# Local attention on one core: inverse norms by logarithm and exponential on ScalarE, queries scaled on GpSimd, the weighed product moved beside the scores, whole heads in one product in first tiles

## The chip, the cores and the metric

The kernel runs on one core of one Trainium2 chip. The core has five engines that work in parallel, each through its own list of instructions in order: TensorE (PE, matrix products; its weight loads are listed as PEld), VectorE (DVE), ScalarE (ACT), GpSimd (POOL), and SyncE (SP), which issues the transfers. They wait for each other on semaphores. The metric is the device time of one execution in microseconds (us); the kernel before took 1667.08 us, the median of 3 runs (1666.07 to 1667.32).

## The reference

```python
x = x + layernorm(random_feature_attention(layernorm(x)))      # stage A, 16 heads of 8
x = x + layernorm(ffn_block(layernorm(x)))                      # two layers of _layer
def _layer(x, ...):                                             # 8 heads of 64, window 64
    h = shift_token(x)                                          # half the columns from the row before
    q, k, v = split(h @ wqkv)
    q = l2norm(q) * qs;  k = l2norm(k) * ksc                    # per row and head
    q, k = rotary_xpos(q, k)
    o = local_attention(q, k, v)       # each 64-row window sees itself and the window before it
    x = x + o @ wo
    h = shift_token(x);  h = layernorm(h) * lg + lb
    a, g = split(h @ w1 + b1)
    return x + (a * gelu(g)) @ w2 + b2
```
There are 32 sequences of 256 rows and 128 columns, and all is float32. l2norm divides by the root of the sum of squares, bounded below at 1e-12.

## The kernel before

The program goes through five stages in time: stage A (the first attention), then for each of the two layers the local attention (stage T) and the gated feed-forward (stage F). The change lies in stage T, whose functions are t_pe, t_act, t_dve and t_pool, one list for each engine.

Stage T cuts the 8192 rows into 64 tiles of 128 rows, two for each sequence (X.t is 0 for the first tile and 1 for the second). It is a software pipeline written out by hand. In a slot each engine runs its list once, every step of the list on a tile of its own age: `Tile(l, i, p, s, lag)` with lag 0 is the tile that enters in this slot, lag 4 the one that leaves. A layer has 68 slots, for 64 tiles and four slots of drain; in slots 4 to 63, 60 of the 68, every step of the list has a tile. Slots 8 to 59 are a hardware loop (t_slots), the rest is straight code. Nothing but the order of each list and the semaphores sets the order of the work.

The steps of a tile, with the names that the trace shows:
- turn_h transposes the input `hs` into PSUM, turned_h (ACT) copies it to `hT`; project_q, project_k and project_v are products with `wqkv_s` (128x512 each).
- rotate_q, add_q, swapped_k, straight_k and add_k (DVE) apply the rotary tables: `m1q`, `m2q`, their sum `qrot`; `m1k`, `m2k`, their sum `ka`. squares_q and squares_k (ACT) square the projections into `sq`.
- sums (DVE) reduces `sq` to `ss`, 16 sums of squares a row (8 heads of q, 8 of k). power (POOL) bounds `ss` and raises it to -1/2: `rr`. norm_k (POOL) multiplies `ka` by its part of `rr`: `krot`. The queries aren't scaled; their factor enters the exponentials.
- turn_q and turn_k transpose `qrot` and `krot`, turned_q (DVE) and turned_k (ACT) copy them out to `qT`, `kT`; scores adds the masks (four bf16 products) and 32 products of queries and keys.
- peak (DVE) takes each head's maximum `mx` from PSUM; minus_peak multiplies it by -1 and by `rr` to `nb`; exps (ACT) runs two groups of four exponentials over 128x128 (heads even and odd) with bias `nb`, scale `rr` and row sums `ls`.
- inverse (DVE) takes 1/`ls`, share (POOL) multiplies the probabilities `pr` by it; turn_even and turn_odd transpose them, ACT copies them to `pT`; weigh is the product with the values `vt` (a window's earlier half from `ve` in second tiles, brought by a transfer early_values); weighed (ACT) copies to `oT`; out_project multiplies by `wo_s`, residual (DVE) adds `yt` into `yn`.

Of the kernel before, what the change touches and what calls it, by code (L numbers as in the profile page):

```python
# [31 lines left out]
TINY = 2.0 ** -60  # L32
LN_EXP, GELU = "natural_log_exp_and_others", "gelu_and_others"


def rotary_tables(tokens):
# [11 lines left out]
    tabs = [np.cos(fr) * sc * 8.0, sign * np.sin(fr) * sc * 8.0, np.cos(fr) / sc, sign * np.sin(fr) / sc]  # L48
    out = np.stack(tabs).astype(np.float32)
# [34 lines left out]
def build(nc, x, w_qkv, w_out, b_out, rf, wqkv, q_scale, k_scale, wo, ln_g, ln_b, w1, b1, w2, b2, out,  # L84
# [17 lines left out]
    with ExitStack() as ctx:  # L102
# [181 lines left out]
        def sa(name, shape, dt=F32):  # L284
# [77 lines left out]
        mx = sb("mx", [P, 2 * UH])  # L362
# [441 lines left out]
        def t_pool(pool, l, i, p, s):  # L804

            def power(X):
                if not X.live:
                    return
                r = 2 * X.p + X.t
                pool.wait_ge(T["ss"], X.x + 1)  # L810
                apart(pool)
# [23 lines left out]
            power(Tile(l, i, p, s, 1))  # L835
# [20 lines left out]
        def t_act(act, l, i, p, s):  # L856
# [50 lines left out]
            def exps(X, e):  # L907
# [4 lines left out]
                for j in range(UH):  # L912
                    h = 2 * j + e
# [3 lines left out]
                a.then_inc(T[("pe", "po")[e]], 1)  # L917

# [7 lines left out]

            turned_h(Tile(l, i, p, s, 0))
            weighed(Tile(l, i, p, s, 4))
# [7 lines left out]
            values(Tile(l, i, p, s, 1))  # L936

        def t_dve(dve, l, i, p, s):
# [8 lines left out]
            def sums(X):  # L947
# [4 lines left out]
                until(dve, T["rr"], X.x - 3)  # L952
# [673 lines left out]
```

## Time and profile before

| What | Value |
|---|---|
| three runs, median (lowest to highest) | 1667.08 us (1666.07 to 1667.32) |
| the profiled execution's own time, and its span | 1664.15 us, 1662.4 us |
| busy: PE, DVE, ACT, POOL | 1586.0, 1445.4, 1250.6, 1168.7 us |
| share of the span: PE, DVE, ACT, POOL | 95%, 87%, 75%, 70% |
| granted TensorE clock, mean | 0.994 of full speed |

Busy times are means over all stages. The ends of matrix products are modelled, so 95% busy does not say that PE is at its peak. From a row of the timeline to the next on the same engine is the time that the first really took of that engine, as instructions overlap at their ends; the durations shown are longer.

### The profile page before, as it was taken

What the parts mean: (1) busy time and instruction counts of PE and PEld (TensorE: products, weight loads), DVE (VectorE), ACT (ScalarE), POOL (GpSimd) and SP (SyncE); (2) the same over time, 40 slices, a digit from 0 to 9 for tenths busy, and PEclk for the clock granted to TensorE, in tenths of its full rate; (3) what the DMA queues carried; (4) which work ended last, traced back from release to release, by engine and by line L of the source; (5) the groups of instructions that cost most, each with busy time, mean ns of one, the idle gap of its engine ahead of it and who ended that gap; (6) DMA issues with size and microseconds to landing.
All of it is one profiled execution on the core that took longest, in us unless ns stands there. A gap on an engine that the chain in (4) does not pass through costs nothing. (4 is left out here: it accounts for less than half of the span.)

```text
span 1662.4 us, 54648 instructions
## 1 busy us (share of the span) xinstructions
PE 1586.0 (95%) x18117; PEld 1094.6 (66%) x18117; DVE 1445.4 (87%) x3252; ACT 1250.6 (75%) x3556; POOL 1168.7 (70%) x1145
## 2 busy tenths in 40 slices
PE   6999999699999999999989989999999999998997
PEld 4666666367767777677756646777677776775664
DVE  4899999899999999999877769999999999996996
ACT  4888888489999999999932239999999999994221
POOL 2798988787777777777732237777777777774664
PEclk9999999999999999999999999999999999999999
DMA  3322221111111111111233311111111111113442
GB/s 115 77 63 63 63 59 51 52 43 45 38 44 35 44 35 44 37 42 44 53 83 95 88 42 36 43 43 39 44 35 44 35 44 36 43 44 83 122 126 83
DMA packets 201098, 93.80 MB, mean 56 GB/s; under 512 B 82578, under 2 KB 192060, under 8 KB 201020
## 3 DMA queue, kind: packets, MB, share of 16 engines
q1 hardware_dynamic: 201020, 92.80, 21.2%
q8 instruction: 44, 0.72, 0.2%
q14 instruction: 34, 0.28, 0.1%
HBM read 50.74 MB, written 25.23 MB: 46 GB/s over the span
## 5 line engine op out<-in xcount | busy, mean ns | idle before, releaser
L914 ACT ACTIVATE pr<-banks,nb,rr 128x128 f32<-128x128 f32 x1024 | 454.0, 457 | 22.3 <-DVE nb L983 18.5
L815 POOL TENSOR_TENSOR rr<-ss,half_neg 128x16 f32<-128x16 f32 x128 | 374.5, 2926 | 19.0 <-POOL ss L812 17.0
L832 POOL TENSOR_TENSOR pr<-pr,rl 128x512 f32<-128x512 f32 x256 | 266.5, 1042 | 99.4 <-DVE rl L945 99.4
L1290 ACT ACTIVATE f_g<-banks,b_s 128x512 f32<-128x512 f32 (+1 forms) x96 | 65.8, 685 | 202.3 <-PE banks L1374 193.1
L953 DVE TENSOR_REDUCE ss<-sq 128x16 f32<-128x1024 f32 x128 | 156.1, 1220 | 70.7 <-ACT sq L863 58.5
L914 ACT ACTIVATION_READ_ACCUMULATOR pr<-banks,nb,rr 128x1 f32 x1024 | 209.2, 204 | 0.0
L961 DVE TENSOR_REDUCE mx<-banks 128x8 f32<-128x1024 f32 x128 | 155.5, 1215 | 6.2 <-PE banks L1096 6.2
L823 POOL TENSOR_TENSOR krot<-ka,rr 128x512 f32<-128x512 f32 x128 | 134.3, 1049 | 22.0 <-POOL rr L815 11.6
L1042 PE MATMUL banks<-ident,pr 128*128 128x128 f32 x1024 | 140.4, 280 | 5.9 <-POOL pr L832 5.9
L1164 PE MATMUL banks<-pT,vt 128*64 128x64 f32 x3072 | 137.4, 224 | 0.0
L1147 PE MATMUL banks<-wo_s,oT 128*128 128x128 f32 x1024 | 136.3, 276 | 0.1
L1113 PE MATMUL banks<-wqkv_s,hT 128*128 128x512 f32 x256 | 131.7, 596 | 4.4 <-ACT hT L870 4.4
L1054 PE MATMUL banks<-wqkv_s,hT 128*128 128x512 f32 x256 | 132.8, 601 | 0.0
L1096 PE MATMUL banks<-kT,qT 64*64 64x128 f32 x2048 | 132.7, 269 | 0.0
L1136 PE MATMUL banks<-wqkv_s,hT 128*128 128x512 f32 x256 | 131.6, 596 | 0.0
L1042 PEld LDWEIGHTS banks<-ident,pr 128*128 128x128 f32 x1024 | 109.6, 141 | 28.3 <-issue 21.7
L1147 PEld LDWEIGHTS banks<-wo_s,oT 128*128 128x128 f32 x1024 | 125.3, 193 | 0.4 <-ACT oT L884 0.3
L969 DVE TENSOR_TENSOR ka<-m1k,m2k 128x512 f32<-128x512 f32 x128 | 122.5, 957 | 0.1
L1164 PEld LDWEIGHTS banks<-pT,vt 128*64 128x64 f32 x3072 | 117.3, 138 | 7.8 <-issue 0.3
L1096 PEld LDWEIGHTS banks<-kT,qT 64*64 64x64 f32 x2048 | 118.8, 133 | 0.0
L812 POOL TENSOR_SCALAR ss<-ss 128x16 f32<-128x16 f32 x128 | 32.5, 254 | 120.7 <-DVE ss L953 120.6
L905 ACT COPY pT<-banks 128x512 f32<-128x512 f32 x128 | 75.1, 586 | 56.2 <-PE banks L1042 56.2
(125 smaller groups left out, 4111.0 us busy)
## 6 DMA issues: line engine op xcount, KB each, us to landing
ve<-vt SPq DMA_DIRECT2D x128, 128.0 KB, 2.2
hs<-y_d SPq DMA_DIRECT2D x128, 64.0 KB, 2.0
yt<-y_d SPq DMA_DIRECT2D x64, 128.0 KB, 2.1
y_d<-yn SPq DMA_DIRECT2D x64, 128.0 KB, 2.0
f_h<-y_d SPq DMA_DIRECT2D x128, 64.0 KB, 2.0
f_y<-y_d SPq DMA_DIRECT2D x64, 128.0 KB, 2.2
xa<-in_L_attn_x SPq DMA_DIRECT2D x32, 128.0 KB, 2.1
xr<-in_L_attn_x SPq DMA_DIRECT2D x32, 128.0 KB, 2.4
```

The lines of the kernel that those rows point to most:

```text
L815: nc.gpsimd.tensor_tensor(rr[:, r, :], ss[:, r, :], half_neg[:], ALU.pow).then_inc(T["rr"], 1)
L823: nc.gpsimd.tensor_tensor(krot[:, X.t, :].rearrange("p (h d) -> p h d", d=DH), ka[:, X.t, :].rearrange("p (h d) -> p h d", d=DH), rr[:, 2 ...
L832: nc.gpsimd.tensor_tensor(pr[:, e], pr[:, e], rl[:, e].unsqueeze(2).broadcast_to([P, UH, P]), ALU.mult).then_inc(T[("ne", "no")[e]], 1)
L914: a = nc.scalar.activation(pr[:, e, j, :], bank[e][:, j * P:(j + 1) * P], ACT.Exp, bias=nb[:, X.t, UH * e + j:UH * e + j + 1], scale=rr[:, ...
L953: nc.vector.tensor_reduce(ss[:, 2 * X.p + X.t, :], sq[:].rearrange("p (h d) -> p h d", d=DH), AX.X, ALU.add).then_inc(T["ss"], 1)
L961: nc.vector.tensor_reduce(mx[:], psA[0].rearrange("p (j k) -> p j k", k=P), AX.X, ALU.max).then_inc(T["mx"], 1)
L1042: m = nc.tensor.transpose(b[:, j * P:(j + 1) * P], src[:, j * P:(j + 1) * P], ident[:])
L1054: nc.tensor.matmul(v_bank(X)[:], hT[:, X.t, :], wqkv_s[:, l, 2 * INNER:], start=True, stop=True).then_inc(T["v_ps"], 1)
L1096: m = nc.tensor.matmul(o, q, own, start=False, stop=True, skip_group_check=True)
L1113: nc.tensor.matmul(q_bank(X)[:], hT[:, X.t, :], wqkv_s[:, l, 0:INNER], start=True, stop=True).then_inc(T["q_ps"], 1)
L1147: m = nc.tensor.matmul(bank[5][:, 0:D], oT[:, X.t, c, :], wo_s[:, l, c, :], start=(c == 0), stop=(c == 3))
L1164: m = nc.tensor.matmul(bank[4][64 * e:64 * e + 64, j * P + 64 * w:j * P + 64 * w + 64], vt[:, X.p, X.t, h, :] if w else early, pT[:, e, j, ...
```

## The change

It does five things, all in stage T.
1. power on GpSimd is gone. bounded (DVE) bounds `ss`, logarithm (ACT) takes the logarithm of it (times 2^20) into `rr`, and root (ACT) the exponential of -1/2 times that. The factor 2^-10 that this leaves is made good in the rotary tables (RAISE).
2. norm_q (GpSimd) multiplies the queries by their part of `rr` in place, and turn_q waits for it (semaphore qn). So the exponentials have no scale operand from memory any more, and minus_peak is gone: peak writes the negated maximum to `nb`.
3. In first tiles weigh takes a head's 128 rows in one product, 8 products in place of 16. (Both windows read the tile's own values, and probabilities outside the window are zero.)
4. weigh moves from tile age 3 to 4 and project_v from 1 to 2, both ahead of the scores in the slot; out_project stands between project_q and project_k; values (ACT) follows.
5. On DVE add_q goes from age 1 to 0 and sums from age 1, at the head of the slot, to age 0, at its end; residual stands after rotate_q, and the second inverse ahead of add_k. On ACT weighed and values head the slot.

```diff
+RAISE = 2.0 ** 20
+    tabs = [t * RAISE ** 0.5 for t in tabs]
...
         def t_pool(pool, l, i, p, s):
-            def power(X):
...
-                nc.gpsimd.tensor_scalar(ss[:, r, :], ss[:, r, :], 1e-24, None, ALU.max).then_inc(T["ssm"], 1)
-                pool.wait_ge(T["ssm"], X.x + 1)
-                until(pool, T["po"], X.x - 3)
-                nc.gpsimd.tensor_tensor(rr[:, r, :], ss[:, r, :], half_neg[:], ALU.pow).then_inc(T["rr"], 1)
+            def norm_q(X):
...
+                pool.wait_ge(T["qrot"], X.x + 1)
+                pool.wait_ge(T["rr"], X.x + 1)
+                q = qrot[:, X.t, :].rearrange("p (h d) -> p h d", d=DH)
+                nc.gpsimd.tensor_tensor(q, q, rr[:, 2 * X.p + X.t, 0:HEADS].unsqueeze(2).broadcast_to([P, HEADS, DH]),
+                                        ALU.mult).then_inc(T["qn"], 1)
...
-            power(Tile(l, i, p, s, 1))
+            norm_q(Tile(l, i, p, s, 1))
...
         def t_act(act, l, i, p, s):
...
-                                             bias=nb[:, X.t, UH * e + j:UH * e + j + 1],
-                                             scale=rr[:, 2 * X.p + X.t, h:h + 1], accum_out=ls[:, e, j:j + 1])
+                                             bias=nb[:, X.t, UH * e + j:UH * e + j + 1], accum_out=ls[:, e, j:j + 1])
...
+            def logarithm(X):
...
+                act.wait_ge(T["ssm"], X.x + 1)
+                until(act, T["krot"], X.x - 3)
+                nc.scalar.activation(rr[:, r, :], ss[:, r, :], ACT.Ln, scale=RAISE).then_inc(T["lg"], 1)
+
+            def root(X):
...
+                act.wait_ge(T["lg"], X.x + 1)
+                nc.scalar.activation(rr[:, r, :], rr[:, r, :], ACT.Exp, scale=-0.5).then_inc(T["rr"], 1)
...
         def t_dve(dve, l, i, p, s):
...
-                nc.vector.tensor_reduce(mx[:], psA[0].rearrange("p (j k) -> p j k", k=P), AX.X, ALU.max
-                                        ).then_inc(T["mx"], 1)
+                nc.vector.tensor_reduce(nb[:, X.t], psA[0].rearrange("p (j k) -> p j k", k=P), AX.X, ALU.max,
+                                        negate=True).then_inc(T["nb"], 1)
...
+            def bounded(X):
...
+                dve.wait_ge(T["ss"], X.x + 1)
+                nc.vector.tensor_scalar(ss[:, r, :], ss[:, r, :], 1e-24, None, ALU.max).then_inc(T["ssm"], 1)
...
         def t_pe(pe, l, i, p, s):
...
-                pe.wait_ge(T["qrot"], X.x + 1)
+                pe.wait_ge(T["qn"], X.x + 1)
...
+                if X.t == 0:
+                    for j in range(UH):
                         for e in range(2):
+                            m = nc.tensor.matmul(bank[4][64 * e:64 * e + 64, j * P:(j + 1) * P],
+                                                 vt[:, X.p, 0, 2 * j + e, :], pT[:, e, j, :], start=True, stop=True)
...
             turn_h(Tile(l, i, p, s, 0))
+            project_v(Tile(l, i, p, s, 2))
+            weigh(Tile(l, i, p, s, 4))
             scores(Tile(l, i, p, s, 2))
...
-            weigh(Tile(l, i, p, s, 3))
             turn_k(Tile(l, i, p, s, 1))
-            project_v(Tile(l, i, p, s, 1))
```

On VectorE, around the border between two slots of the loop, the rows before are these (ss is the sums of squares, nb the exponentials' bias, ka and krot the keys, m1q and m2q the rotated queries' halves).
```order
L969 TENSOR_TENSOR ka<-m1k,m2k 128x512 [waits T_krot,T_km]
L945 RECIPROCAL rl<-ls 128x4 [waits T_no,T_po]
L387 REGISTER_ALU [waits T_ks,T_qs]
L953 TENSOR_REDUCE ss<-sq 128x16 [waits T_rr]
L961 TENSOR_REDUCE mx<-banks 128x8 [waits T_nb,T_s_ps]
L983 SCALAR_TENSOR_TENSOR nb<-mx,rr 128x8 [waits T_po,T_mx]
L976 TENSOR_TENSOR qrot<-m1q,m2q 128x512 [waits T_qT_ps,T_qm]
```
At the same border the changed kernel has these.
```order
L959 RECIPROCAL rl<-ls 128x4 [waits T_no,T_po]
L983 TENSOR_TENSOR ka<-m1k,m2k 128x512 [waits T_krot,T_km]
L388 REGISTER_ALU [waits T_ks,T_qs]
L967 TENSOR_REDUCE ss<-sq 128x16 [waits T_lg]
L997 TENSOR_SCALAR ss<-ss 128x16 [waits T_ss]
L975 TENSOR_REDUCE nb<-banks 128x8 [waits T_po,T_s_ps]
```
The second inverse has gone ahead of add_k, the bound of ss stands between the sums and the peak, and the small step that made nb is out.

On ScalarE, from the end of a slot (kT, then the squares of k) to the first exponential of the next, the rows before are these.
```order
L924 COPY kT<-banks 128x4x128 [waits T_s_ps,T_kT_ps]
L863 ACTIVATE sq<-banks 128x512 [waits T_ss,T_km]
L877 COPY vt<-banks 128x512 [waits T_o_ps,T_v_ps]
L868 REGISTER_ALU
L870 COPY hT<-banks 128x128 [waits T_v_ps,T_hT_ps]
L884 COPY oT<-banks 128x512 [waits T_w_ps,T_o_ps]
L905 COPY pT<-banks 128x512 [waits T_o_ps,T_pe_ps]
L891 COPY pT<-banks 128x512 [waits T_o_ps,T_po_ps]
L914 ACTIVATE pr,ls<-banks,nb,rr 128x128 [waits T_pe_ps,T_nb]
```
In the changed kernel they are these.
```order
L936 COPY kT<-banks 128x4x128 [waits T_s_ps,T_kT_ps]
L862 ACTIVATE sq<-banks 128x512 [waits T_ss,T_km]
L883 COPY oT<-banks 128x512 [waits T_w_ps,T_o_ps]
L876 COPY vt<-banks 128x512 [waits T_o_ps,T_v_ps]
L867 REGISTER_ALU
L869 COPY hT<-banks 128x128 [waits T_v_ps,T_hT_ps]
L388 REGISTER_ALU [waits T_ssm]
L922 ACTIVATE rr<-ss 128x16 [waits T_krot]
L929 ACTIVATE rr<-rr 128x16 [waits T_lg]
L904 COPY pT<-banks 128x512 [waits T_o_ps,T_pe_ps]
L890 COPY pT<-banks 128x512 [waits T_o_ps,T_po_ps]
L912 ACTIVATE pr,ls<-banks,nb 128x128 [waits T_pe_ps,T_nb]
```
The logarithm and the root stand between hT and the two copies of pT, the exponentials read one operand less, and oT and vt now come before hT.

On TensorE, from the product for k to the end of the slot's list, the rows before are these (first tile; qrot and krot are the rotated queries and keys, hs the input, REGISTER_ALU and ISA rows compute or pass semaphore values).
```order
L1136 MATMUL banks<-wqkv_s,hT 128x512 [waits T_v]
L1042 MATMUL banks<-ident,qrot 128x128 [waits T_pTe,T_qrot]
L1042 MATMUL banks<-ident,qrot 128x128 x3
L387 REGISTER_ALU [waits T_oT]
L1147 MATMUL banks<-wo_s,oT 128x128 [waits T_hT]
L1147 MATMUL banks<-wo_s,oT 128x128 x3
L1164 MATMUL banks<-pT,vt 64x64 [waits T_oT,T_pTo,T_pTe]
L1164 MATMUL banks<-pT,vt 64x64 x15
L1042 MATMUL banks<-ident,krot 128x128 [waits T_pTo,T_krot]
L1042 MATMUL banks<-ident,krot 128x128 x3
L1054 MATMUL banks<-wqkv_s,hT 128x512 [waits T_qs]
```
In the changed kernel, from the same product over the border of the slot, they are these.
```order
L1147 MATMUL banks<-wqkv_s,hT 128x512 [waits T_v]
L1053 MATMUL banks<-ident,qrot 128x128 [waits T_pTe,T_qn]
L1053 MATMUL banks<-ident,qrot 128x128 x3
L1053 MATMUL banks<-ident,krot 128x128 [waits T_pTo,T_krot]
L1053 MATMUL banks<-ident,krot 128x128 x3
L1071 ISA
L388 ISA [waits T_h_in1]
L1075 MATMUL banks<-ident,hs 128x128 [waits T_yn]
L1065 MATMUL banks<-wqkv_s,hT 128x512 [waits T_qs]
L1173 MATMUL banks<-pT,vt 64x128 [waits T_oT,T_pTo,T_pTe]
L1173 MATMUL banks<-pT,vt 64x128 x7
L1096 MATMUL banks<-masks,ident_b 64x512 [waits T_po,T_qT,T_kT]
```
weigh and project_v (vt, hT) have gone behind the transposition of the next tile's input and stand right ahead of the scores; turn_k follows turn_q with nothing between.

## Rows read from the trace of the kernel before

**Rows 1.** Stretch of stage T: busy us of PE, PEld, DVE, ACT, POOL (instructions), granted clock.
```profile
500.00:600.00 100.00, 98.52 (x1228) 70.57 (x1227) 91.78 (x162) 91.29 (x298) 77.15 (x63) 1.00 0.16 39
```
**Rows 2.** Line 961 (peak, once a slot) in layer two's loop: shortest/median/longest ns, first and last start.
```profile
L961 DVE TENSOR_REDUCE mx<-banks x59: 1212/1215/1216, 1016.5 to 1487.4; 128x8 f32<-128x1024 f32 x59
```
**Rows 3.** Timeline of one slot on DVE and ACT: start, duration, instruction, [idle before <-releaser].
```profile
617.32 1.22 DVE L953 TENSOR_REDUCE ss<-sq 128x16 f32<-128x1024 f32 x1 [0.53 <-ACT sq L863]
618.46 1.21 DVE L961 TENSOR_REDUCE mx<-banks 128x8 f32<-128x1024 f32 x1
619.71 0.17 DVE L983 SCALAR_TENSOR_TENSOR nb<-mx,rr 128x8 f32<-128x8 f32 x1
...
619.91 0.46 ACT L914 ACTIVATE pr<-banks,nb,rr 128x128 f32<-128x128 f32 x1 [0.16 <-DVE nb L983]
...
621.90 0.60 ACT L898 ACTIVATE sq<-banks 128x512 f32<-128x512 f32 x1
622.40 0.45 ACT L914 ACTIVATE pr<-banks,nb,rr 128x128 f32<-128x128 f32 x1
...
624.16 0.59 ACT L924 COPY kT<-banks 128x512 f32<-128x512 f32 x1
624.64 0.60 ACT L863 ACTIVATE sq<-banks 128x512 f32<-128x512 f32 x1
...
625.43 1.22 DVE L953 TENSOR_REDUCE ss<-sq 128x16 f32<-128x1024 f32 x1 [0.46 <-ACT sq L863]
```
**Rows 4.** Timeline of POOL in the same slot.
```profile
619.15 2.92 POOL L815 TENSOR_TENSOR rr<-ss,half_neg 128x16 f32<-128x16 f32 x1 [0.16 <-POOL ss L812]
622.29 1.04 POOL L823 TENSOR_TENSOR krot<-ka,rr 128x512 f32<-128x512 f32 x1 [0.22 <-POOL rr L815]
```
**Rows 5.** Timeline of PE in the same slot, and weigh of the next.
```profile
616.77 0.41 PE L1085 MATMUL banks<-masks,ident_b 64*64 64x512 bf16 x4
...
618.91 1.02 PE L1113 MATMUL banks<-wqkv_s,hT 128*128 128x512 f32 x2
...
622.06 1.15 PE L1164 MATMUL banks<-pT,vt 128*64 128x64 f32 x32
623.39 0.66 PE L1042 MATMUL banks<-ident,krot 128*128 128x128 f32 x4 [0.18 <-POOL krot L823]
...
624.95 0.41 PE L1085 MATMUL banks<-masks,ident_b 64*64 64x512 bf16 x4
...
630.24 0.34 PE L1164 MATMUL banks<-pT,ve 128*64 128x64 f32 x4
...
631.10 0.29 PE L1164 MATMUL banks<-pT,vt 128*64 128x64 f32 x4
```
**Rows 6.** Groups of ACT instructions by line and shape: count, busy us, mean ns.
```profile
L914 ACT ACTIVATE pr<-banks,nb,rr 128x128 f32<-128x128 f32 x1024 | 454.0, 457 | 22.3 <-DVE nb L983 18.5
...
L898 ACT ACTIVATE sq<-banks 128x512 f32<-128x512 f32 x128 | 76.5, 597 | 30.3 <-DVE m2q L742 17.6
...
L1290 ACT ACTIVATE f_g<-banks,b_s 128x512 f32<-128x512 f32 x64 | 44.0, 687 | 75.0 <-PE banks L1374 65.8 <-DVE f_u L1327 9.2
L870 ACT COPY hT<-banks 128x128 f32<-128x128 f32 x128 | 39.5, 309 | 1.1 <-PE banks L1064 1.0
```
**Rows 7.** add_k (ka) by line; then timelines of POOL and DVE where a product overlaps it.
```profile
L969 DVE TENSOR_TENSOR ka<-m1k,m2k 128x512 f32<-128x512 f32 x128 | 122.5, 957 | 0.1
...
329.49 1.04 POOL L832 TENSOR_TENSOR pr<-pr,rl 128x512 f32<-128x512 f32 x1
...
329.61 1.47 DVE L969 TENSOR_TENSOR ka<-m1k,m2k 128x512 f32<-128x512 f32 x1
...
986.53 0.68 DVE L969 TENSOR_TENSOR ka<-m1k,m2k 128x512 f32<-128x512 f32 x1
...
986.67 1.44 POOL L823 TENSOR_TENSOR krot<-ka,rr 128x512 f32<-128x512 f32 x1
```
**Rows 8.** Timeline of PE in the first slots of layer one: first turn_k.
```profile
312.00 1.11 PE L1042 MATMUL banks<-ident,krot 128*128 128x128 f32 x4 [3.57 <-POOL krot L823]
```

More of the change, by code:

```diff
@@ L925, in turned_k @@
                                ).then_inc(T["kT"], 1)
+            weighed(Tile(l, i, p, s, 4))
+            values(Tile(l, i, p, s, 2))
             turned_h(Tile(l, i, p, s, 0))
-            weighed(Tile(l, i, p, s, 4))
+            logarithm(Tile(l, i, p, s, 1))
+            root(Tile(l, i, p, s, 1))
             turned_even(Tile(l, i, p, s, 3))
@@ L951, in sums @@
                 dve.wait_ge(T["ks"], X.x + 1)
-                until(dve, T["rr"], X.x - 3)
+                until(dve, T["lg"], X.x - 3)
                 nc.vector.tensor_reduce(ss[:, 2 * X.p + X.t, :], sq[:].rearrange("p (h d) -> p h d", d=DH), AX.X,
@@ L976, in add_q @@
                 nc.vector.tensor_tensor(qrot[:, X.t, :], m1q[:], m2q[:], ALU.add).then_inc(T["qrot"], 1)
-            def minus_peak(X):
+            def bounded(X):
                 if not X.live:
                     return
-                dve.wait_ge(T["mx"], X.x + 1)
-                until(dve, T["po"], X.x - 1)
-                nc.vector.scalar_tensor_tensor(
-                    out=nb[:, X.t].rearrange("p (e j) -> p e j", e=2), in0=mx[:].rearrange("p (e j) -> p e j", e=2),
-                    scalar=-1.0, in1=rr[:, 2 * X.p + X.t, 0:HEADS].rearrange("p (j e) -> p e j", e=2),
-                    op0=ALU.mult, op1=ALU.mult).then_inc(T["nb"], 1)
+                r = 2 * X.p + X.t
+                dve.wait_ge(T["ss"], X.x + 1)
+                nc.vector.tensor_scalar(ss[:, r, :], ss[:, r, :], 1e-24, None, ALU.max).then_inc(T["ssm"], 1)
             def turned_q(X):
@@ L1023, in straight_k @@
                 straight(nc.vector, k_bank(X), m1k[:], l, 2, X.t).then_inc(T["km"], 1)
-            sums(Tile(l, i, p, s, 1))
+            bounded(Tile(l, i, p, s, 1))
             peak(Tile(l, i, p, s, 2))
-            minus_peak(Tile(l, i, p, s, 2))
-            add_q(Tile(l, i, p, s, 1))
             rotate_q(Tile(l, i, p, s, 0))
+            residual(Tile(l, i, p, s, 4))
+            add_q(Tile(l, i, p, s, 0))
             swapped_k(Tile(l, i, p, s, 0))
@@ L1032, in t_dve @@
             straight_k(Tile(l, i, p, s, 0))
-            residual(Tile(l, i, p, s, 4))
             turned_q(Tile(l, i, p, s, 1))
+            inverse(Tile(l, i, p, s, 2), 1)
             add_k(Tile(l, i, p, s, 0))
-            inverse(Tile(l, i, p, s, 2), 1)
+            sums(Tile(l, i, p, s, 0))
         def t_pe(pe, l, i, p, s):
@@ L1158, in weigh @@
                     pe.wait_ge(T[f"ve{X.p}"], 32 * half_count(X.n))
-                for j in range(UH):
-                    for w in range(2):
+                if X.t == 0:
+                    for j in range(UH):
                         for e in range(2):
-                            h = 2 * j + e
-                            early = vt[:, X.p, 0, h, :] if X.t == 0 else ve[:, X.p, h, :]
-                            m = nc.tensor.matmul(bank[4][64 * e:64 * e + 64, j * P + 64 * w:j * P + 64 * w + 64],
-                                                 vt[:, X.p, X.t, h, :] if w else early,
-                                                 pT[:, e, j, 64 * w:64 * w + 64], start=True, stop=True)
+                            m = nc.tensor.matmul(bank[4][64 * e:64 * e + 64, j * P:(j + 1) * P],
+                                                 vt[:, X.p, 0, 2 * j + e, :], pT[:, e, j, :], start=True, stop=True)
+                else:
+                    for j in range(UH):
+                        for w in range(2):
+                            for e in range(2):
+                                h = 2 * j + e
+                                m = nc.tensor.matmul(bank[4][64 * e:64 * e + 64, j * P + 64 * w:j * P + 64 * w + 64],
+                                                     vt[:, X.p, 1, h, :] if w else ve[:, X.p, h, :],
+                                                     pT[:, e, j, 64 * w:64 * w + 64], start=True, stop=True)
                 m.then_inc(T["o_ps"], 1)
@@ L1180, in t_pe @@
             project_q(Tile(l, i, p, s, 0))
+            out_project(Tile(l, i, p, s, 4))
             project_k(Tile(l, i, p, s, 0))
             turn_q(Tile(l, i, p, s, 1))
[L1183 to L1184 removed]
             turn_k(Tile(l, i, p, s, 1))
[L1186 removed]
         def t_slots(eng, slot, ahead, behind):
```

15 lines of the change are left out of this document (7 added, 8 removed), and 2 rows, old and new, of the table T.

## Prediction

> **What bounds the kernel now.** I read the busy time of a stretch of stage T first [rows 1]. No engine of the four is far from full: in 100 us PE is busy 98.52, DVE 91.78, ACT 91.29, POOL 77.15. So no share of busy time names the limit; it has to come from one slot.
>
> How long is a slot? peak runs once in each. From the first to the last of 59 starts there are 58 slots in 470.9 us [rows 2], so 8.12 us. Busy shares times 8.12 give each engine's work in a slot: DVE 7.45 us, ACT 7.41, POOL 6.26.
>
> The timeline of one slot shows what closes it [rows 3]. DVE starts sums at 617.32, and starts it again at 625.43 after an idle 0.46 that squares_k on ACT ends. Between them lies a ring through DVE and ACT: sums 1.14 to the start of peak, peak 1.25, minus_peak 0.20, four exponentials 1.99 (with a short wait for m2q in it), squares_q 0.50, four exponentials 1.76, turned_k 0.48, squares_k and its signal 0.79: together 8.11, the whole slot.
>
> A second ring is as long. sums also starts power, whose pow takes 2.92 us on POOL, then norm_k 1.04 [rows 4], and only then can PE turn krot (623.39) [rows 5], from which turned_k (624.16) and squares_k follow. turned_k could have started no earlier for either reason.
>
> PE is the third. weigh starts at 622.06 and needs 0.98 (in the next slot its last four start at 631.10, 0.86 after its first, and four more take 0.12), but turn_k starts 1.33 after it. So PE waited 0.35 of the 8.18 from masks to masks, and its own work is 7.83 [rows 5].
>
> **The change part by part.**
>
> *Scale operand.* Each of the eight exponentials of a slot loses an operand read from memory. The trace has no exponential of this shape without it. Bounds: a 128x512 function with a bias from memory takes 687 ns, one without 597, so 90 per operand; a 128x128 copy without either takes 309 and the exponential with two takes 457, so 74 each [rows 6]. I take 90, from instructions of one shape that differ in the operand: 8 x 0.09 = 0.72 us of ACT; at 74, 0.59. Below both is zero, if the read-out of the row sums behind each exponential sets its pace and not the exponential; that is a rival.
> The Trainium skill, "ScalarE: Activation LUTs", section "What ACT_TABLE_LOAD costs", says that each such pointer operand adds about 93 ns. By it the saving would be 0.74.
>
> *Power to ACT.* POOL loses pow and the bound ahead of it and gains norm_q, a product of norm_k's shape at 1.04 [rows 4]: its work falls to about 4.1, and it is not a bound. ACT gains two functions of 16 columns. From 512 columns at 597 and 128 at 309 [rows 6], a column costs 0.75 ns, so 16 columns 225 ns. The root must wait until the logarithm has landed (0.25), and takes 0.12 until the next start, since 512-wide functions overlap the next by that much (0.60 long, 0.48 apart [rows 3]). That is 0.37 more on ACT; a bound from above is two of 309, 0.62. Both functions are in the table set that stage T already loads, as stage A alternates them, so I count no table load. ACT's work becomes 7.41 - 0.72 + 0.37, about 7.1.
>
> *DVE.* minus_peak (0.17) [rows 3] goes, bounded comes, also on a tiny tile; I give it the same 0.17. Moved steps keep their cost. DVE's work stays at 7.45 or below.
>
> *The rings after.* The first is now: squares_k and signal 0.79, sums 1.22 and landing 0.04, bounded 0.17 and signal 0.03, logarithm 0.25, root 0.12, two copies of pT 0.96, four exponentials 1.76 - 0.36, squares_q 0.50, four more 1.40, turned_k 0.48: 7.36 [rows 3]. It goes through the logarithm and not through peak, which takes at most 0.17 + 1.25 = 1.42 from the start of bounded; the copies of pT take 1.53 by the sum above. At the lower operand price it is 7.49. The second ring has lost pow: rr is there about 0.6 after bounded, norm_q and norm_k follow in 2.1, while PE needs krot only after two projections and out_project. So both rings fall well under PE's 7.83.
>
> *PE.* What it waits for in the new order: project_q needs hT, which ACT copies behind oT and vt, so 0.48 + 0.48 + 0.31 [rows 3, 6], 1.3 us, after weigh has landed. Between weigh and project_q PE has the scores and eight transposes, which now take from 616.77 to 618.91, 2.14 us [rows 5]. So there are 0.8 to spare, less the landing of weigh. If that cover were gone, each 0.1 of it would cost 12 us over 120 slots. turn_q and turn_k come later still. The scores wait for kT and qT of the slot before, which have a slack of the same size. So PE should run without waiting.
> weigh in first tiles has half the products at twice the columns. Streamed columns are the same (32 x 64 and 16 x 128), so the lower bound is no gain; if the count of products set its time, half of 0.98, 0.49. Two of them run beside each other before and after, so I stay near the columns and take 0.05 for every second slot.
> The slot becomes 7.83 - 0.025, 7.80.
>
> *Sum.* 60 full slots in each of two layers: 120 x (8.12 - 7.80) = 38 us. The first slots of a layer are a chain and not a stream: PE waits 3.57 for the first krot [rows 8]. There 3.2 of power become about 0.7, and norm_q adds 1.04 ahead of norm_k, 1.5 saved; with later waits of the kind and shorter exponentials in the last slots I take 3 a layer (0 to 5), 6 in all. The profiled execution took 1664.15, so 1664 - 44 = 1620; the runs' median lies 2.9 above it, so **1623**.
>
> **The rivals.**
>
> *The exponentials don't get shorter* (the read-out sets their pace). The first ring is then 7.36 + 0.72 = 8.08, above PE: 120 x 0.04 + 6 = 11 saved, 1656. For it speaks that each exponential is followed by a read-out; against it the 90 ns of the other lines. Chance 0.07.
>
> *DVE and POOL block each other, and it gets slower.* Where a product on POOL had just begun, add_k took 1.47 in place of 0.68; where add_k had begun first, the product took 1.44 in place of 1.04 [rows 7]. POOL now has four such products in a slot, not three, and both adds may fall into them. If both start behind a product each time, DVE has 2 x 0.79 more: 7.18 (7.45 less the 0.27 that add_k loses on average now, 0.957 against 0.68) + 1.58 = 8.76, 0.64 over the slot of now, and 1667 + 77 - 6 = 1738. It decides from 8.12 - 7.18 = 0.94 lost in a slot. Against it: the second inverse stands right ahead of add_k, and POOL's share must get the inverse's signal first, so add_k starts ahead of it; add_q comes when norm_k should be done. Chance 0.08. With one add held, DVE is at 7.97: 120 x 0.15 + 6 saved, 1643, chance 0.03.
> The Trainium skill, "GPSIMD Engine Reference", section "8. Key points", says that POOL shares its SBUF interfaces with VectorE, with contention where an instruction of DVE has two SBUF inputs, which add_q and add_k have and the products on PSUM haven't. It agrees with [rows 7], and whoever goes by it alone would expect this rival's time.
>
> *It does not do what it says.* POOL's pow may hang on nothing once the ACT ring is equally long, and a new wait on PE (hT behind weigh and oT) may hold the slot at 8.12: 1667, chance 0.05.
>
> *More than that*: weigh halves in first tiles (60 x 0.44) and the first slots give 5 a layer: 1623 - 26 - 4 = 1593, chance 0.04.
>
> **How the numbers follow.** My forecast has 0.73, and its own range is 1608 to 1638, 0.125 us a slot up or down. The range 1604 to 1652 leaves out the slower case, no change, half of the unshortened exponentials and the last case, 0.2 in all. About 0.2%, 3 us, is what can be told from no change here. Faster: 0.73 + 0.07 + 0.03 + 0.04 = 0.87; same 0.05; slower 0.08.
>
> **What would show it.** In the profile after: exponentials near 0.37 us and 0.35 apart; starts of peak 7.8 apart; DVE idle ahead of peak or rotate_q; no wait of turn_k for krot in the loop; PE back to back over the border of the slot. Exponentials still at 0.45, add_k or add_q above 1 us, or PE idle ahead of project_q or the scores would each show a step wrong. What would make it wrong altogether is a wait between lists that I placed with slack and that has none.

## The result

The changed kernel took 1611.81 us (median of 4 runs, 1611.58 to 1611.90), the kernel before 1666.95 (median of 4 runs, 1666.07 to 1667.32): a ratio of 0.967 with an interval of 0.9653 to 0.9686, 55.1 us less. The forecast was 1623 us and faster, with 1608 to 1638 as its own range. The profiled execution of the changed kernel took 1611.8 us with a span of 1610.0; before, the two were 1664.15 and 1662.4, so the profiles differ by 52.4.

### The profile after

The stretch of stage T that [rows 1] shows for the kernel before, in the same columns:
```profile
500.00:600.00 100.00, 100.00 (x1169) 72.32 (x1165) 91.64 (x168) 91.55 (x338) 57.82 (x52) 1.00 0.17 42
```
PE has gone from 98.52 to 100.00 of 100 us. DVE and ACT are at their old shares, but of a shorter slot. Its length comes from peak, now at line 975, in the same way as in [rows 2]:
```profile
L975 DVE TENSOR_REDUCE nb<-banks x58: 1221/1225/1226, 1002.1 to 1443.5; 128x8 f32<-128x1024 f32 x58
```
That is 57 slots in 441.4 us, 7.744 us each, against 8.12 before. So DVE's work in a slot is 0.9164 x 7.744 = 7.10 us, ACT's 7.09, POOL's 4.48.

The share of the engines in the chain that ended last, from the page, names PE:
```profile
PE 88%; POOL 4%; issue 3%; DVE 3%; ACT 1%; DMA 0%; SPq 0%; POOLq 0%; DVEq 0%; ACTq 0%
```
The timeline of PE over one slot answers to [rows 5] (start, duration, instruction):
```profile
601.12 0.41 PE L1096 MATMUL banks<-masks,ident_b 64*64 64x512 bf16 x4
...
602.34 1.09 PE L1053 MATMUL banks<-ident,pr 128*128 128x128 f32 x8
603.27 1.02 PE L1124 MATMUL banks<-wqkv_s,hT 128*128 128x512 f32 x2
604.13 1.05 PE L1158 MATMUL banks<-wo_s,oT 128*128 128x128 f32 x8
605.02 1.02 PE L1147 MATMUL banks<-wqkv_s,hT 128*128 128x512 f32 x2
605.88 0.60 PE L1053 MATMUL banks<-ident,qrot 128*128 128x128 f32 x4
606.32 0.60 PE L1053 MATMUL banks<-ident,krot 128*128 128x128 f32 x4
606.75 0.27 PE L1075 MATMUL banks<-ident,hs 128*128 128x128 f32 x1
606.86 1.02 PE L1065 MATMUL banks<-wqkv_s,hT 128*128 128x512 f32 x2
607.82 1.09 PE L1173 MATMUL banks<-pT,vt 128*64 128x128 f32 x16
608.84 0.41 PE L1096 MATMUL banks<-masks,ident_b 64*64 64x512 bf16 x4
```
No row has an idle time behind it: neither turn_k nor any other step waits, and the border of the slot (from project_v over weigh to the masks) is closed. The others now wait for PE. In the timeline of ACT, DVE and POOL (which answers to [rows 3, 4]) the brackets name it:
```profile
601.24 0.59 ACT L883 COPY oT<-banks 128x512 f32<-128x512 f32 x1 [0.39 <-PE banks L1180]
...
602.20 0.28 ACT L869 COPY hT<-banks 128x128 f32<-128x128 f32 x1
...
602.63 0.22 ACT L922 ACTIVATE rr<-ss 128x16 f32<-128x16 f32 x1
602.88 0.22 ACT L929 ACTIVATE rr<-rr 128x16 f32<-128x16 f32 x1
603.03 0.59 ACT L904 COPY pT<-banks 128x512 f32<-128x512 f32 x1
...
604.33 0.69 DVE L747 TENSOR_TENSOR m1q<-banks,ltab 128x512 f32<-128x512 f32 x1 [0.62 <-PE banks L1124]
...
606.14 0.36 ACT L912 ACTIVATE pr<-banks,nb 128x128 f32<-128x128 f32 x1
...
607.17 0.38 ACT L912 ACTIVATE pr<-banks,nb 128x128 f32<-128x128 f32 x1
...
608.27 0.66 DVE L983 TENSOR_TENSOR ka<-m1k,m2k 128x512 f32<-128x512 f32 x1
608.44 1.40 POOL L831 TENSOR_TENSOR pr<-pr,rl 128x512 f32<-128x512 f32 x1 [0.22 <-DVE rl L959]
```
The copy of oT waits 0.39 us for weigh, the first rotation of q 0.62 for project_q. Logarithm and root take 0.25 and 0.15 to the next start. From the first of four exponentials to the last there are 1.03 us, 0.343 from start to start. add_k takes 0.66 us with a product of POOL beside it; it is the product that takes 1.40 in place of 1.04.

The groups by line, for [rows 6, 7]:
```profile
L912 ACT ACTIVATE pr<-banks,nb 128x128 f32<-128x128 f32 x1024 | 364.0, 380 | 2.8 <-DVE nb L975 2.8
...
L983 DVE TENSOR_TENSOR ka<-m1k,m2k 128x512 f32<-128x512 f32 x128 | 84.6, 661 | 0.1
```
An exponential takes 380 ns where it took 457, add_k 661 where it took 957 on the mean.

**Where the 52.4 us of the profiles came from.** 120 full slots at 8.119 (470.9 us over 58 slots [rows 2]) less 7.744, 0.375 each, give 45.0 us; the remaining 7.4 lie in the first and last slots and between the layers. (The starts of peak in layer two show some of it: the first two are 7.05 us apart where it was 8.01, the last two 6.72 where it was 7.58.)

### The profile page after: what moved, and what is told of

The parts are those of the page before. It is cut to its first block, busy times and chain, and to the rows that moved or that the text cites. A ratio compares the mean times of both kernels' runs of the same rounds, so it can differ in the third digit from the quotient of the medians.

```text
span 1610.0 us, 52601 instructions
## 1 busy us (share of the span) xinstructions
PE 1554.9 (97%) x17093; PEld 1079.9 (67%) x17093; DVE 1405.9 (87%) x3252; ACT 1208.5 (75%) x3812; POOL 939.6 (58%) x1017
## 4 chain that ended last, share of the span: by engine, by line
PE 88%; POOL 4%; issue 3%; DVE 3%; ACT 1%; DMA 0%; SPq 0%; POOLq 0%; DVEq 0%; ACTq 0%
PE banks L1053 14%; PE banks L1065 7%; PE banks L1158 7%; PE banks L1124 6%; PE banks L1147 6%; PE banks L1390 5%; PE banks L1405 5%; PE banks L1395 5%; PE banks L1180 4%; PE banks L1173 4%; PE banks L1115 3%; PE banks L1107 3%; PE banks L1096 3%; PE banks L622 2%; PE banks L580 2%
## 5 line engine op out<-in xcount | busy, mean ns | idle before, releaser
L831 POOL TENSOR_TENSOR pr<-pr,rl 128x512 f32<-128x512 f32 x256 | 310.7, 1214 | 274.3 <-DVE rl L959 274.3
L912 ACT ACTIVATE pr<-banks,nb 128x128 f32<-128x128 f32 x1024 | 364.0, 380 | 2.8 <-DVE nb L975 2.8
L813 POOL TENSOR_TENSOR qrot<-qrot,rr 128x512 f32<-128x512 f32 x128 | 133.5, 1043 | 155.9 <-ACT rr L929 155.9
L912 ACT ACTIVATION_READ_ACCUMULATOR pr<-banks,nb 128x1 f32 x1024 | 224.3, 219 | 0.0
L975 DVE TENSOR_REDUCE nb<-banks 128x8 f32<-128x1024 f32 x128 | 156.7, 1224 | 5.9 <-PE banks L1107 5.5
L747 DVE TENSOR_TENSOR m1q<-banks,ltab 128x512 f32<-128x512 f32 x128 | 88.5, 691 | 73.5 <-PE banks L1124 73.5
L883 ACT COPY oT<-banks 128x512 f32<-128x512 f32 x128 | 75.2, 587 | 52.9 <-PE banks L1180 31.0
L1053 PEld LDWEIGHTS banks<-ident,qrot 128*128 128x128 f32 x512 | 63.4, 141 | 72.9 <-issue 63.6
L1390 PE MATMUL banks<-f_hT,w_s 128*128 128x512 f32 (+1 forms) x192 | 100.9, 607 | 1.6 <-DVE f_hT L1332 1.5
L1405 PEld LDWEIGHTS banks<-w_s,f_u 128*128 128x128 f32 (+1 forms) x768 | 90.5, 191 | 17.4 <-issue 12.2
```

Source lines behind the costliest of these rows:

```text
L831: nc.gpsimd.tensor_tensor(pr[:, e], pr[:, e], rl[:, e].unsqueeze(2).broadcast_to([P, UH, P]), ALU.mult).then_inc(T[("ne", "no")[e]], 1)
L975: nc.vector.tensor_reduce(nb[:, X.t], psA[0].rearrange("p (j k) -> p j k", k=P), AX.X, ALU.max, negate=True).then_inc(T["nb"], 1)
L1053: m = nc.tensor.transpose(b[:, j * P:(j + 1) * P], src[:, j * P:(j + 1) * P], ident[:])
L1390: nc.tensor.matmul(bank[2 + c % 2][0:w, :], w1_s[:, l, HID + c * P:HID + c * P + w], f_hT[:, p, :], start=True, stop=True).then_inc(G["g_p ...
L1405: j = nc.tensor.matmul(bank[6 + p][:, t * P:(t + 1) * P], f_u[0:HW[c], p, c, t * P:(t + 1) * P], w2_s[0:HW[c], l, c, :], start=(c == 0), s ...
```

## The experiments

Theory A says: the two rings through ACT and POOL have fallen below PE's work, PE sets the slot now, and each part of the change is worth what it takes off the longest of the three. The main rival, B, says that the gain is the sum of work taken off the engines, wherever it lies, or comes from the new order alone. Each run was timed beside the kernel before on its chip, which took 1666.87 us beside the first four told here, 1665.83 beside the next three and 1666.84 beside the last. The slot lengths below are those of peak in layer two, as above.

### The scale operand alone

The exponentials of the changed kernel read a scale from memory again, a column of ones.
```diff
+            nc.gpsimd.memset(one_s[:], 1.0).then_inc(set_c, 1)
...
+        one_s = sb("one_s", [P, 1])
...
-                                             bias=nb[:, X.t, UH * e + j:UH * e + j + 1], accum_out=ls[:, e, j:j + 1])
+                                             bias=nb[:, X.t, UH * e + j:UH * e + j + 1], scale=one_s[:, 0:1],
+                                             accum_out=ls[:, e, j:j + 1])
```


> The changed kernel with a scale operand from memory (a column of ones) put back on the eight exponentials, nothing else. Theory A (after the change PE's own work sets the slot at 7.75 us, and the ring through sums, bounded, logarithm, exponentials and squares of k is only some 0.3 below it): the exponentials go from 0.38 to about 0.46 us, the ring grows by 8 x 0.09 = 0.72 to about 8.15, it takes over, and the slot grows by 0.4: 120 x 0.4 = 48 us, about 1660. Rival B (ACT has room, the operand was never in a binding ring): slot 7.75 as before, within 5 us of 1612. Rival C (the read-out of the sums sets the pace of the exponentials): durations and time unchanged.

Measured: 1661.08 us (1660.46 to 1663.3), ratio 0.9967 (0.9956 to 0.9978). Nearly the whole gain is gone. The slot is 8.10 us (59 slots in 477.6). The share of busy time, in the columns of [rows 1]:
```profile
500.00:600.00 100.00, 98.70 (x1151) 70.17 (x1153) 88.98 (x161) 92.86 (x322) 55.56 (x50) 1.00 0.16 39
```
PE is no longer full. A piece of the timelines of DVE and ACT shows add_k, what DVE and ACT wait for now, and the distance of the exponentials:
```profile
606.91 0.68 DVE L986 TENSOR_TENSOR ka<-m1k,m2k 128x512 f32<-128x512 f32 x1
...
607.94 1.22 DVE L970 TENSOR_REDUCE ss<-sq 128x16 f32<-128x1024 f32 x1 [0.36 <-ACT sq L864]
...
609.40 0.22 ACT L925 ACTIVATE rr<-ss 128x16 f32<-128x16 f32 x1 [0.52 <-DVE ss L1000]
...
610.72 0.47 ACT L914 ACTIVATE pr<-banks,nb,one_s 128x128 f32<-128x128 f32 x1
...
612.03 0.48 ACT L914 ACTIVATE pr<-banks,nb,one_s 128x128 f32<-128x128 f32 x1
```
ACT no longer waits for PE but for the bounded sums, the sums wait for squares_k on ACT, and in the chain that ended last ACT has 41% and PE 29%. Four exponentials span 1.31 us from the first start to the last, 0.437 each, against 0.343 without the operand: 93 ns for it. The Trainium skill, "ScalarE: Activation LUTs", section "What ACT_TABLE_LOAD costs", gives about 93 ns for such a pointer operand; the trace agrees. Eight of them add 0.75, but the slot grew from 7.74 to 8.10, by 0.36 only. As it is the ring through sums, logarithm and exponentials that closes the slot here, it stood 0.39 below PE before the operand came back, at about 7.35. Against B: pow, minus_peak and half of weigh's products in first tiles were still gone and the new order was in place, and yet 6 us of 55 were left. It also decides on another source of gain that the rows suggest: add_k, which a product of POOL had stretched to 957 ns on the mean, takes 0.68 us here as well, so those 0.3 us a slot do not make the gain by themselves.

### Pow on GpSimd again

Logarithm and root are out of the changed kernel; POOL takes the power ahead of norm_q, and the factor in the tables is out too.
```diff
-    tabs = [t * RAISE ** 0.5 for t in tabs]
...
+                nc.gpsimd.tensor_tensor(rr[:, r, :], ss[:, r, :], half_neg[:], ALU.pow).then_inc(T["rr"], 1)
...
+            power(Tile(l, i, p, s, 1))
             norm_q(Tile(l, i, p, s, 1))
...
-            logarithm(Tile(l, i, p, s, 1))
-            root(Tile(l, i, p, s, 1))
```


> The changed kernel with the inverse root made by pow on GpSimd again (one 128x16 pow in place of the two functions on ACT), the order and all else as changed. Theory A (two rings were equally long before, and pow's had to go too): the ring sums 1.25, bounded 0.2, pow 2.95, norm_q 1.05, norm_k 1.05, turn_k 0.6, turned_k 0.5, squares_k and signal 0.8 is about 8.5, so the slot goes to 8.4 to 8.7 and the time to 1690 to 1725, with PE waiting for krot in every slot. Rival B (GpSimd has room, 58% busy, and pow was hidden): GpSimd fuller, the time within 5 us of 1612.

Measured: 1792.9 us (1792.38 to 1794.57), ratio 1.0756 (1.0739 to 1.0772): slower, as A said, but by far more than its numbers. The slot is 9.12 us (63 in 574.4). POOL's timeline over a slot, with the row of PE that waits for it:
```profile
603.42 2.90 POOL L811 TENSOR_TENSOR rr<-ss,half_neg 128x16 f32<-128x16 f32 x1 [1.08 <-DVE ss L1002]
606.46 1.04 POOL L819 TENSOR_TENSOR qrot<-qrot,rr 128x512 f32<-128x512 f32 x1
607.46 1.49 POOL L828 TENSOR_TENSOR krot<-ka,rr 128x512 f32<-128x512 f32 x1
608.92 2.56 POOL L837 TENSOR_TENSOR pr<-pr,rl 128x512 f32<-128x512 f32 x2
...
609.01 0.66 PE L1058 MATMUL banks<-ident,krot 128*128 128x128 f32 x4 [0.80 <-POOL krot L828]
```
It is the second ring of the prediction with norm_q in it, as the expectation had it (1.00 for its 1.05). turn_k waits for norm_k, the squares and the sums for turn_k, and pow waits 1.08 for the bounded sums. What the expectation had too low is mostly norm_k: it falls together with add_q on DVE and takes 1.49 in place of 1.04, and turn_k starts 1.55 after it, where the sum of 8.4 had 1.05. From start to start POOL's own work is 3.04 + 1.00 + 1.46 and 2.56 for the shares, 8.06, so with these overlaps POOL by itself would be above PE's 7.74. The move to ScalarE is a condition of the gain: with the other parts of the change in place, pow on POOL costs 181 us.

### More work on TensorE

turn_h transposes its tile three times in place of once.
```diff
+                nc.tensor.transpose(bank[5][:, 0:P], hs[:, X.p, X.t, :], ident[:])
+                nc.tensor.transpose(bank[5][:, 0:P], hs[:, X.p, X.t, :], ident[:])
                 nc.tensor.transpose(bank[5][:, 0:P], hs[:, X.p, X.t, :], ident[:]).then_inc(T["hT_ps"], 1)
```


> The changed kernel with the transposition of the input done three times in place of once (same result), so PE alone has about 0.22 us more work in a slot. Theory A (PE's own work sets the slot): the slot grows by all of it, 128 x 0.22 = 28 us less a little in the first and last slots: 1634 to 1642. Rival B (a ring through ACT and DVE sets it, PE only looks full): within 5 us of 1612.

Measured: 1637.22 us (1636.13 to 1637.54), ratio 0.9821 (0.9806 to 0.9836): 25.4 more than the changed kernel. PE's timeline shows 0.11 us for each transposition:
```profile
607.24 0.27 PE L1075 MATMUL banks<-ident,hs 128*128 128x128 f32 x1
607.35 0.27 PE L1076 MATMUL banks<-ident,hs 128*128 128x128 f32 x1
607.46 0.27 PE L1077 MATMUL banks<-ident,hs 128*128 128x128 f32 x1
607.57 1.02 PE L1065 MATMUL banks<-wqkv_s,hT 128*128 128x512 f32 x2
```
Two more a slot are 0.22, and the slot grew from 7.744 to 7.96 (58 in 461.7 us): every nanosecond of PE is on the path. This shows the middle part of A by itself.

### Whole heads, taken out of the changed kernel

In first tiles weigh does 16 products of 64 rows again.
```diff
-                        for e in range(2):
-                            m = nc.tensor.matmul(bank[4][64 * e:64 * e + 64, j * P:(j + 1) * P],
-                                                 vt[:, X.p, 0, 2 * j + e, :], pT[:, e, j, :], start=True, stop=True)
+                        for w in range(2):
+                            for e in range(2):
+                                m = nc.tensor.matmul(bank[4][64 * e:64 * e + 64, j * P + 64 * w:j * P + 64 * w + 64],
+                                                     vt[:, X.p, 0, 2 * j + e, :],
+                                                     pT[:, e, j, 64 * w:64 * w + 64], start=True, stop=True)
```


> The changed kernel with weigh in first tiles in 16 products of 64 columns again. Theory A (PE sets the slot, so what a whole-head product saves is saved in full; the trace after shows 1.02 against 1.08 us): 64 x 0.06 = 4 us more, about 1616. Rival B (the count of products sets the time of weigh): 64 x 0.49 = 31 us more. Rival C (PE does not bind): no difference.

Measured: 1617.46 us (1615.63 to 1618.51), ratio 0.9704 (0.969 to 0.9717), 5.6 above the changed kernel; by the spans, 1614.2 against 1610.0, it is 4.2. weigh of a first tile in PE's timeline:
```profile
607.39 1.15 PE L1174 MATMUL banks<-pT,vt 128*64 128x64 f32 x32
608.48 0.41 PE L1096 MATMUL banks<-masks,ident_b 64*64 64x512 bf16 x4
```
It takes 1.09 to the masks, and 1.02 as whole heads (607.82 to 608.84 above). 0.07 for 60 of 120 slots is 4. With the count of products halved, a fifteenth of the time went: weigh's time goes by the streamed columns, which are the same, and not by the count.

### Whole heads, alone in the kernel before

The same edit of weigh's first tiles, made in the kernel before, with nothing else.


> The kernel before with only the whole-head products of first tiles. Theory A (before, PE waited about 0.3 us in each slot, and rings through ACT and POOL set it): no gain, within 2 us of 1667. Rival B (PE set the slot before already): 64 x 0.06 = 4 us or more faster.

Measured: 1666.38 us (1664.91 to 1666.97), ratio 1.0003 (0.9994 to 1.0012): no difference. The rows of PE show where the saving goes:
```profile
622.89 1.09 PE L1162 MATMUL banks<-pT,vt 128*64 128x128 f32 x16
624.23 0.66 PE L1042 MATMUL banks<-ident,krot 128*128 128x128 f32 x4 [0.24 <-POOL krot L823]
```
weigh starts 1.34 us ahead of turn_k, as in [rows 5] (1.33), and the wait for krot is 0.24 in place of 0.18. The same edit is worth 4 to 6 us behind the other parts of the change and nothing ahead of them, which a sum of work (B) can't give.

### The new arithmetic in the old order

The changed kernel with the lists of PE, ACT and DVE put back in the order of before (weigh at age 3, project_v, add_q and sums at age 1, and so on).
```diff
+            sums(Tile(l, i, p, s, 1))
             bounded(Tile(l, i, p, s, 1))
             peak(Tile(l, i, p, s, 2))
+            add_q(Tile(l, i, p, s, 1))
...
-            add_q(Tile(l, i, p, s, 0))
...
-            sums(Tile(l, i, p, s, 0))
...
```


> The changed arithmetic (bounded, logarithm and root, norm_q, no scale operand, whole heads) in the order of before: sums at age 1 at the head of DVE's list with bounded behind it, add_q at age 1 behind peak, weigh at age 3 and project_v at age 1 behind out_project. Theory A (the order is needed, as norm_q now stands between add_q and turn_q): a ring through PE, scores to peak 1.35, add_q 0.7, norm_q 1.1, turn_q 0.44, out_project 0.99, weigh 1.0, turn_k 0.49, project_v 0.86, turn_h 0.21, scores 1.45, is about 8.6, so the slot is near 8.6 and the time 1710 to 1735, slower than before the change. Rival B (the arithmetic alone brings the gain and the order is incidental): 1612 to 1622.

Measured: 1753.92 us (1753.43 to 1754.91), ratio 1.0528 (1.0512 to 1.0544): slower than before, as A said, and somewhat more than its numbers. The slot is 8.88 us (63 in 559.1). The waits of the stretch from 400 to 800 us (total, times, longest):
```profile
POOL qrot L813 <- DVE qrot L990: 158.6, 45, 3.6
...
PE banks L1053 <- POOL qrot L813: 36.3, 45, 0.9
```
norm_q now stands between add_q, which the old order has behind peak, and turn_q. In every slot POOL waits 3.5 us for add_q, then PE 0.8 for POOL, and turned_k, the squares and the sums follow late. So the arithmetic does not gain without the order: it puts a step on GpSimd into the path of the queries, and the order (add_q a whole slot earlier) takes it out again. The order alone with the old arithmetic was not run; the nearest to it are the runs with the scale operand and with pow, which kept the order and came to 1661 and 1793 us.

### A try for less: whole heads in the scores too

In first tiles the scores are 8 products of 128 rows by 128 keys in place of 16 over 64 rows each.
```diff
-                for c in range(UH):
+                for c in range(UH if X.t == 0 else 0):
+                    for e in range(2):
+                        r = 64 * e
+                        m = nc.tensor.matmul(bank[e][:, c * P:(c + 1) * P], qT[r:r + 64, X.t, c, :],
+                                             kT[r:r + 64, X.p, c, 1 - X.t, :], start=False, stop=True,
+                                             skip_group_check=True)
...
+                for c in range(0 if X.t == 0 else UH):
...
```


> The changed kernel with the scores of first tiles in 8 products of 128 queries by 128 keys in place of 16 by window (the masks already hide the keys of the other window). Theory A (PE sets the slot): the 32 passes take 0.98 us now, 16 passes of 128 columns on two row groups take between 0.43 and 0.9; at 0.87 it gains 64 x 0.1 = 6 us, about 1605, and never falls below about 7.45 a slot, where the next ring lies. Rival B (a ring through ACT and DVE sets the slot): within 2 us of 1612.

Measured: 1624.53 us (1624.07 to 1626.91), ratio 0.9753 (0.974 to 0.9766): 12.7 slower than the changed kernel, where a gain was expected. PE's timeline:
```profile
612.67 0.41 PE L1096 MATMUL banks<-masks,ident_b 64*64 64x512 bf16 x4
613.01 1.16 PE L1102 MATMUL banks<-kT,qT 64*128 64x128 f32 x16
614.11 1.09 PE L1053 MATMUL banks<-ident,pr 128*128 128x128 f32 x8
```
The scores take 1.10 us, above the bound of 0.9 that the expectation set, and 0.97 in the four-part form of the changed kernel (609.08 to 610.05); and 0.34 pass from the masks to the first of them, in place of 0.24. That is 0.23 for every second slot, 14 us over 60 slots; the slot grew by 0.108 on the mean (58 in 455.4 us), 12.9 over 120. It failed as a gain, and it shows once more that each change of PE's work is on the path.

### What the place of a step on TensorE costs

The step-by-step times of PE, below, showed whole-array steps at 0.1 us more where weigh or the masks follow them. So turn_h was moved in the changed kernel from ahead of project_v to between weigh and the masks, with no other edit.
```diff
-            turn_h(Tile(l, i, p, s, 0))
             project_v(Tile(l, i, p, s, 2))
             weigh(Tile(l, i, p, s, 4))
+            turn_h(Tile(l, i, p, s, 0))
             scores(Tile(l, i, p, s, 2))
```


> The changed kernel with turn_h moved from ahead of project_v to between weigh and the masks on PE; no product is added or removed. Theory C: a step over the whole array takes about 0.1 us longer to the next start where a step over a part of it (weigh, masks and scores) follows. Before, this stands twice in a slot (out_project 0.99 in place of 0.89, turn_h 0.22 in place of 0.11); in the changed kernel once (project_v 0.96 in place of 0.86). With turn_h between weigh and the masks it stands twice again: the slot grows from 7.74 to about 7.85 us, so 120 x 0.11 = 13 us more than the changed kernel, about 1625 us (1620 to 1630), with turn_h at 0.2 us and project_v still at 0.96. Rival D: the longer steps belong to the products themselves (project_v reads another part of the weights than before, out_project another tile's age) and not to their neighbours: the time stays at 1612 (within 3 us) and turn_h at 0.11. By either theory hT comes some 0.1 us later on ScalarE, which has that much to spare.

Measured: 1629.59 us (1627.45 to 1630.23), ratio 0.9778 (0.9762 to 0.9794): 17.8 more than the changed kernel. C has the direction and the places, and D, by which nothing would have changed, is out; the size is above C's. PE's timeline:
```profile
612.71 1.02 PE L1065 MATMUL banks<-wqkv_s,hT 128*128 128x512 f32 x2
613.66 1.09 PE L1173 MATMUL banks<-pT,vt 128*64 128x128 f32 x16
614.69 0.33 PE L1075 MATMUL banks<-ident,hs 128*128 128x128 f32 x1
614.95 0.41 PE L1096 MATMUL banks<-masks,ident_b 64*64 64x512 bf16 x4
```
From its start to the masks turn_h takes 0.26, where it takes 0.11 ahead of project_v (606.75 to 606.86 above); project_v still takes 0.95. The slot is 7.896 us (57 in 450.1), 0.152 longer, and 120 of these are 18.2. Both neighbours of turn_h now work on a part of the array, and C had counted only the passage ahead of it to the masks, not the one from weigh back to the whole array. That one has a price too: in the run in the old order, turn_k stands right behind weigh and does not wait, and takes 0.49 to the next step, where it takes 0.44 behind turn_q:
```profile
1206.84 0.66 PE L1053 MATMUL banks<-ident,krot 128*128 128x128 f32 x4
1207.33 1.02 PE L1065 MATMUL banks<-wqkv_s,hT 128*128 128x512 f32 x2
```
The two passages, 0.10 and 0.05, make up the 0.15. No kernel tried here beats the changed one.

## Why the prediction was right, point by point, and what it missed

- **What bound the kernel before.** Right, as far as the runs go: two rings, through DVE and ACT and through POOL, and PE just below. The whole heads alone gave nothing, the scale operand put back gave 8.10 us again, and pow put back made the POOL ring the longest. That ring then holds norm_q too, though; that it was as long as the first one before the change is read from [rows 3 to 5], and no run shows it alone.
- **The scale operand.** 0.09 us per exponential was taken, 0.72 a slot, with 0.59 and 0 as bounds. From start to start it is 93 ns, 0.75 a slot. The durations of the rows differ by less, 457 to 380; 74, the lower price, was close to that difference, but the start-to-start time is what the ring feels.
- **Power to ACT.** Logarithm 0.25 and root 0.12 were taken; 0.25 and 0.15 are the rows. ACT's work came out at 7.09 for "about 7.1", the first ring at about 7.35 for 7.36.
- **The waits on PE.** Right: project_q was to have 0.8 to spare behind hT, and hT has landed at 602.48 (602.20 + 0.28) where project_q starts at 603.27. In the loop no other wait appeared (PE busy 100.00 of 100 us).
- **POOL's work.** Missed: about 4.1 was expected, 4.48 measured. One share in each slot runs beside add_k and takes 1.40 (0.36 more). As POOL has 3 us free in a slot, this cost nothing.
- **DVE and POOL block each other** (the rival on the slower side). It did not happen, for the reason given: the second inverse lies right ahead of add_k, the share starts 0.17 behind it, and add_k keeps its 0.66. The Trainium skill, "GPSIMD Engine Reference", section "8. Key points", names the contention; the trace agrees that there is one. But the engine that paid was POOL, by the rows above, and POOL's time is free here. add_k is even 0.30 shorter than before (957 to 661 ns on the mean), which is most of what brought DVE's work from 7.45 to 7.10; the sum had left it at 7.45.
- **PE's own work: the step that missed most.** "Its own work is 7.83", less 0.025 for weigh, gave 7.80; the slot is 7.744. 120 x 0.056 is 6.7 us of the 11.2 by which 1623 was too high. The mean times of PE's steps, each from its start to the start of the next, over 11 slots before (from 1040 us on) and 12 after (from 1010 us on), worked out from the rows of PE's timeline:

| Step | before, us | after, us |
|---|---|---|
| masks, scores, eight transposes | 2.14 | 2.14 |
| project_q, project_k | 1.72 | 1.72 |
| turn_q | 0.44 | 0.44 |
| turn_k | 0.49 | 0.44 |
| out_project | 0.99 | 0.89 |
| weigh, with the wait behind it before | 1.27 | 1.05 |
| project_v | 0.86 | 0.96 |
| turn_h | 0.22 | 0.11 |
| together | 8.13 | 7.75 |

  Two readings were off, in opposite directions. The first is the wait. weigh by itself takes 1.08 as halves (the run without whole heads) and not 0.98, so of its 1.27 before only 0.19 was a wait for krot, not 0.35; and the 0.35 had been taken from a slot of 8.18, longer than the mean. So PE's own work before was about 7.9.
  The second is that "moved steps keep their cost", written of DVE, was taken for PE as well. But a step over the whole array takes 0.1 longer where weigh or the masks, which work on parts of it, come next, and 0.05 longer right behind weigh. Before, out_project (ahead of weigh) and turn_h (ahead of the masks) paid the first, and turn_k (behind weigh) the second; after, only project_v pays, since weigh has the masks behind it. That is 0.15 a slot, some 18 of the 52 us, and the run with turn_h between weigh and the masks, which pays both once more, cost 17.8. So the order of PE's list, which was priced as a matter of waits, is a gain of its own, and that 7.80 came so near 7.744 is in part luck: a wait taken too large stood in for it.
- **Whole heads.** 0.05 was taken for a first tile's weigh; 0.07 is what taking it out showed, so half of 0.98, the far bound, was rightly left to a rival.
- **The edges.** 6 us were taken, 0 to 10 as bounds; 7.4 were found. The step "1.5 saved" for the first keys was wrong. The first turn_k came 13.5 us after the first turn_h before (298.5 to 312.00 [rows 8]), and 12.8 after:
```profile
298.94 0.30 PE L1075 MATMUL banks<-ident,hs 128*128 128x128 f32 x1 [0.62 <-DMA hs<-y_d]
...
310.26 0.66 PE L1053 MATMUL banks<-ident,qrot 128*128 128x128 f32 x4 [1.71 <-POOL qrot L813]
311.71 0.65 PE L1053 MATMUL banks<-ident,krot 128*128 128x128 f32 x4 [0.79 <-POOL krot L822]
```
  So 0.7 was saved there, as turn_q now waits for POOL as well; the rest came in the slots after it, the last ones and between the layers.
- **The median against the profile.** The forecast added 2.9 us, since the profiled execution before lay that far below the median. The one after lies on its median (1611.8 and 1611.81), so the 2.9 fell away. With 7.0 from the slots (45.0 for 38) and 1.4 from the edges (7.4 for 6) that makes 11.3, the miss of 11.2 but for rounding.

## What to carry to other kernels

Where several rings of nearly one length close a slot, shortening one gives little and shortening all gives the distance to the next bound: lay out each ring, price an edit on the ring that it stands in, and when a step is added between two engines move what feeds it earlier by as much. An engine's own work is measured step by step over a dozen slots, not by taking one wait from one slot. On TensorE put the steps that work on parts of the array side by side, as each passage from the whole array to a part, and back, was paid for here.

## What the hardware showed that was not expected

- The passage from a whole-array step to one on parts of the array (128*128 to 128*64 or 64*64 in the rows) costs about 0.1 us, whatever the step: out_project 0.99 for 0.89, project_v 0.96 for 0.86, turn_h 0.22 for 0.11. The passage back costs about 0.05 (turn_k 0.49 for 0.44), and turn_h with a part on either side pays both, 0.26. That the place sets it is shown by the run that moved turn_h alone; that it is the shape of the tiles, and not something else in those neighbours, fits all these places but was not tried apart. The trace shows one thing that goes with it: between whole-array steps the weight load of the next step starts 0.11 or more ahead of its first product (project_v 606.75 and 606.86), and at a passage it starts with it (weigh 607.81 and 607.82, turn_k in the old order 1206.84 for both). That an unhidden load is the cause is not shown.
- When a product of POOL begins just behind an add of DVE, it is POOL that waits: 1.40 in place of 1.04 in every slot, while the add keeps 0.66. When the add begins second, it is the add that gets longer: add_q takes 0.88 on the mean in the run with pow, where norm_q has begun before it, and 0.71 in the changed kernel.
- Merging products over parts of the array need not halve their time. One pass of 512 columns over the whole array takes 0.43 us (two in project_q's 0.86), 0.107 for 128; 16 passes of 64x128 took 1.10, 69 ns each, so they overlapped, but the four-part form did more passes in 0.97.
